# One in four high-part casts of an attention layer moved from ScalarE to VectorE

**Profile.** How to read it: one execution, slowest core, us unless ns; L and a number is a source line. 1 busy time by engine, 2 the same in 40 slices (tenths; PEclk the granted TensorE clock), 3 DMA queues, 4 the chain that set the end, 5 groups by cost and what they waited for, 6 DMA issues and landing times.

```text
span 1334.5 us, 30516 instructions
## 1 busy us (share of the span) xinstructions
PE 1067.7 (80%) x11431; PEld 706.6 (53%) x11431; DVE 1070.0 (80%) x2450; ACT 755.0 (57%) x1410; POOL 723.7 (54%) x799
## 2 busy tenths in 40 slices
PE   5840599990599999559998639989889899986998
PEld 2520499970333333437886516656666655653555
DVE  7889577757899999587896699999998576669784
ACT  4436433330499999324442449999999433325432
POOL 5797677757101230023343269989988647771461
PEclk9975799995755555768999855555555799997999
DMA  9952355543099999327783249999998211110000
GB/s 357 403 236 86 92 126 130 130 139 95 4 200 192 191 194 200 83 68 179 207 207 103 56 94 163 164 157 171 167 167 145 73 45 59 48 49 24 24 25 32
DMA packets 397826, 176.30 MB, mean 132 GB/s; under 512 B 360817, under 2 KB 379505, under 8 KB 395249
## 3 DMA queue, kind: packets, MB, share of 16 engines
q1 hardware_dynamic: 391584, 158.78, 51.9%
q0 software_dynamic: 4800, 13.11, 3.2%
q10 hardware_dynamic: 1296, 2.48, 0.6%
HBM read 63.04 MB, written 22.81 MB: 64 GB/s over the span
## 4 chain that ended last, share of the span: by engine, by line
PE 38%; DVE 21%; ACT 13%; issue 13%; POOL 8%; DMA 6%; ACTq 0%; SPq 0%; POOLq 0%; DVEq 0%
PE s_all L1096 24%; PE bank L1096 4%; ACT arena L1962 4%; POOL ffbuf L868 2%; ACT arena L1907 2%; PE s_all L1314 2%; PE s_all L1507 2%; PE bank L1314 1%; ACT s_all L1951 1%; DVE xt_lo L2080 1%; DVE stats L2059 1%; POOL c_lo L1001 1%; DVE ffbuf L2424 1%; PE s_all L1103 1%; ACT arena L1759 1%
## 5 line engine op out<-in xcount | busy, mean ns | idle before, releaser
L1096 PE MATMUL s_all<-xt_hi,arena 128*96 128x128 f16 (+2 forms) x1448 | 201.2, 276 | 11.3 <-DVE ffbuf L2424 5.8
L1907 ACT ACTIVATE arena<-s_all,small 128x1024 int16<-128x1024 f32 x128 | 154.0, 1204 | 8.3 <-DVE small L2592 5.4
L1507 PE MATMUL s_all<-arena 32*128 32x512 f16 x256 | 130.1, 610 | 10.4 <-ACT arena L1907 9.2
L1096 PEld LDWEIGHTS s_all<-xt_hi,arena 128*128 128x128 f16 (+1 forms) x1448 | 104.8, 106 | 61.6 <-DVE xt_lo L2080 5.9
L1962 ACT ACTIVATE arena<-ffbuf,small 128x256 f32<-128x256 f32 x256 | 114.4, 496 | 22.4 <-DVE small L2671 22.4
L1103 PE MATMUL s_all<-zeros 128*128 128x512 f16 x124 | 39.4, 480 | 106.0 <-DVE moments L2065 57.7
L788 POOL TENSOR_TENSOR arena<-arena,ws_col 128x768 f16<-128x768 f32 (+1 forms) x36 | 50.3, 1398 | 135.5 <-PE bank L1096 120.8
L893 POOL DMA_INDIRECT arena<-rows,slot_misc x24 | 27.8, 1157 | 173.1 <-DVE slot_misc L2226 161.8
L1573 PE MATMUL s_all<-arena 32*128 32x256 f16 x512 | 86.9, 399 | 35.2 <-DVE small L2671 31.9
L1096 PE MATMUL s_all<-arena 128*96 128x96 f16 (+4 forms) x1260 | 103.7, 248 | 7.4 <-DVE arena L2430 4.4
L1096 PEld LDWEIGHTS s_all<-arena 128*96 128x96 f16 (+4 forms) x1260 | 84.8, 115 | 29.3 <-issue 9.7
(11 more groups left out here) (414 smaller groups left out, 2886.9 us busy)
## 6 DMA issues: line engine op xcount, KB each, us to landing
arena<-in_w_pairs SPq DMA_DIRECT2D x16, 1024.0 KB, 9.8
arena<-in_w_experts SPq DMA_DIRECT2D x48, 320.0 KB, 4.4
arena<-in_w_blocks SPq DMA_DIRECT2D x36, 384.0 KB, 3.1
slots<-zeros SPq DMA_DIRECT2D x1, 8064.0 KB, 32.0
outs<-xn SPq DMA_DIRECT2D x63, 128.0 KB, 2.0
arena<-in_w_attn SPq DMA_DIRECT2D x4, 512.0 KB, 10.1
arena<-arena SPq DMA_TRANSPOSE x91, 3.3
x<-in_x_in SPq DMA_DIRECT2D x2, 512.0 KB, 4.6
```

The costliest lines, as they stand in the source:

```text
L1096: m = nc.tensor.matmul(outp, lhs, rhs, start=(first and n == 0), stop=(last and n == len(steps) - 1), skip_group_check=True)
L1507: m = nc.tensor.matmul(bank[2 * (n % S2_BUFS) + h][:, :], turned2[s][0][r:r + 32, i * P:(i + 1) * P], turned2[s][1][r:r + 32, h * HALF:(h ...
L1907: nc.scalar.activation(p2_pair[j % P2_PAIRS][:, first:first + T].bitcast(I16), s2[n % S2_BUFS], ACT.Exp, bias=small[:, 1, s * L2_UNITS + v ...
```

**Starting point.**

| What | Value |
|---|---|
| median of 3 runs | 1334.95 us (1334.15 to 1339.55) |
| profiled execution: its own time, its span | 1336.36 us, 1334.5 us |
| PE busy | 1067.7 us, 80% |
| VectorE busy | 1070.0 us, 80% |
| ScalarE busy | 755.0 us, 57% |
| GpSimd busy | 723.7 us, 54% |
| mask operations of layer 4's attention (line 2671) | start from 764.3 to 1030.9 us |

**Task.**

```python
q, k, v = [split_heads(y) for y in (hidden @ Wq, hidden @ Wk, hidden @ Wv)]   # 32 heads of 8
q = q * cos + rotate_half(q) * sin
k = k * cos + rotate_half(k) * sin
scores = jnp.einsum('bhqd,bhkd->bhqk', q, k) * inv_sqrt_d + attention_mask
w = jax.nn.softmax(jnp.maximum(scores, finfo.min), axis=-1)
attn_output = jnp.einsum('bhqk,bhkd->bhqd', w, v)
a_scores = jnp.einsum('bhqd,bhkd->bhqk', q, a_k) * inv_sqrt_d
a_scores = jnp.tanh(gate) * jax.nn.softmax(a_scores, axis=-1)
attn_output = attn_output + jnp.einsum('bhqk,bhkd->bhqd', a_scores, a_v)
...
return attn_output @ Wo
```

**Modification.** Of every four units n, n % 4 == 1 is now cast by ScalarE, n % 4 == 3 by VectorE (`high_part`), and the two even ones by GpSimd. VectorE issues the cast of unit n - 1 behind the maxima of unit n. GpSimd's `low_part` waits for the cast's semaphore of the engine that made it. The list of semaphores is changed to make room for the new one: two that were not used are left out.

```diff
--- before.py
+++ after.py
@@ -500,6 +500,7 @@
         a4_q2t = [sem(f"a4_q2t{j}") for j in range(2)]
         a4_hi = sem("a4_hi")
         a4_hia = sem("a4_hia")
+        a4_hid = sem("a4_hid")
         a4_lo = sem("a4_lo")
         land4 = [sem(f"land4{j}") for j in range(Y1_BUFS)]
         a4_as = sem("a4_as")
@@ -543,8 +544,8 @@
 
         G = {}
         for l in ATTN_LAYERS:
-            for name in ("sums", "s", "nb", "exp", "pv", "free", "chain", "ot", "oh", "ol", "y") + \
-                        (("staged", "pool", "tp", "te") if l == 2 else ()):
+            for name in ("sums", "s", "exp", "pv", "free", "ot", "oh", "ol", "y") + \
+                        (("nb", "staged", "pool", "tp", "te") if l == 2 else ("chain",)):
                 G[l, name] = sem(f"g{l}_{name}")
 
         def whole(k):
@@ -565,11 +566,19 @@
 
         def act_casts(n):
 
-            return n % 2 == 1
+            return n % 4 == 1
 
         def n_act_casts(n):
 
-            return (n + 0) // 2
+            return (n + 2) // 4
+
+        def dve_casts(n):
+
+            return n % 4 == 3
+
+        def n_dve_casts(n):
+
+            return n // 4
 
         def n_whole(k):
 
@@ -995,9 +1004,11 @@
                         pool.wait_ge(land4[j % HL_PAIRS], stored1(j % HL_PAIRS) + 16 * (j // HL_PAIRS))
                     if act_casts(n):
                         pool.wait_ge(a4_hia, n_act_casts(n) + 1)
+                    elif dve_casts(n):
+                        pool.wait_ge(a4_hid, n_dve_casts(n) + 1)
                     else:
                         nc.gpsimd.tensor_copy(hl[:, 0:HALF], p).then_inc(a4_hi, 1)
-                        pool.wait_ge(a4_hi, n + 1 - n_act_casts(n))
+                        pool.wait_ge(a4_hi, n + 1 - n_act_casts(n) - n_dve_casts(n))
                     nc.gpsimd.tensor_tensor(hl[:, HALF:2 * HALF], p, hl[:, 0:HALF], ALU.subtract).then_inc(a4_lo, 1)
 
                 def adapter_maximum(m):
@@ -2694,6 +2705,14 @@
                                             .rearrange("p t (h d) -> p t h d", h=HPG),
                                             t_o[:, 0:tiles], t_o[:, tiles:], ALU.add).then_inc(G[4, "free"], 1)
 
+                def high_part(n):
+                    dve.wait_ge(G[4, "exp"], n + 1)
+                    j = n // 2
+                    if j >= HL_PAIRS:
+                        dve.wait_ge(land4[j % HL_PAIRS], stored1(j % HL_PAIRS) + 16 * (j // HL_PAIRS))
+                    nc.vector.tensor_copy(p4_hl[n % (2 * HL_PAIRS)][:, 0:HALF], p4[n % P4_BUFS].rearrange("p h k -> p (h k)")
+                                          ).then_inc(a4_hid, 1)
+
                 def adapter_low(k):
                     if not whole(k):
                         j = n_split(k)
@@ -2713,10 +2732,13 @@
                             rotate(qn, first + 4 * (n - 2), first + 4 * n)
                         if n >= LOW_LAG:
                             adapter_low(n - LOW_LAG)
+                        if n and dve_casts(n - 1):
+                            high_part(n - 1)
                         if g and u == 4:
                             normalise(g - 1, 0)
                         if g and u == 12:
                             normalise(g - 1, 1)
+                high_part(L4_ALL - 1)
                 for k in range(L4_ALL - LOW_LAG, L4_ALL):
                     adapter_low(k)
                 for half in range(2):
```

**Forecast.** ScalarE bound layer 4's attention at 31.64 of 31.90 us a group; VectorE would then bind at 30.12 + 4 x 0.42 = 31.8 us, leaving the group about as long. Forecast 1334 us, between 1326 and 1347.

**Outcome.** Run time stayed within half a per cent, up by 0.38%.

| | before | after |
|---|---|---|
| median | 1336.24 us (20 runs) | 1342.32 us (20 runs) |
| after / before | | 1.0038, 95% interval 1.0025 to 1.0051 |
| span of the profiled execution | 1334.5 us | 1337.7 us |
| first to last start of the mask operations of layer 4 | 764.3 to 1030.9, 266.6 us | 762.2 to 1034.4, 272.2 us |

The account below looks back on a forecast made before the run.

Parts of the forecast that it names:

- ScalarE bound the stage, and the bound would move to VectorE: Layer 4's attention, 765 to 1035 us: ScalarE busy 31.64 of 31.90 us a group; after the change VectorE binds at 31.8.
- ScalarE would fall to 29.5 us in a group: Same stage: four of eight casts a group leave ScalarE, each holding it 0.53 us, so it falls to about 29.5 us.
- Four casts of 0.42 us on VectorE, 31.8 us in a group, no change: Same stage: VectorE's 30.12 us plus 4 x 0.42 makes 31.8 us, so a group is about as long as before.
- the rival that had the hold: Same stage: casts held while GpSimd works, 0.43 us more each, 1348 us; slower by over 0.5% had chance 0.25.
- The way to the other side, casts held up while GpSimd works: VectorE's SBUF casts: 0.43 us more each, 33.5 us a group, 1348 us; slower by over 0.5% had chance 0.25.
- A gain needs casts near 0.35 us and no waits of VectorE for ScalarE: VectorE in the stage: condition for a gain; faster by over 0.5% had chance 0.22.
- The later low part is hidden: Unit 3's low part comes about one unit later; GpSimd's idle 2.4 us and the transposes' lead should mostly hide it.

**Why the prediction was right in its bound and wrong in VectorE's sum.**

**Main cause.** The four casts of a group moved the bound of layer 4's attention from ScalarE to VectorE, and VectorE's SBUF-to-SBUF operations are held there while a GpSimd subtraction or cast runs. The new casts take 653 ns on average where an unhindered one takes 411, and the normalising additions, which were not changed, 785 where they took 295. With GpSimd's own instructions cut from 512 to 32 columns the changed kernel takes 0.9952 of the time before (0.9935 to 0.9970), where it takes 1.0038 without the cut; the same cut leaves the kernel before at 1.0015 (0.9998 to 1.0032). So the holds cost 0.86%, some 11 us, and with most of them gone the changed kernel is 6 us faster than the kernel before.

**ScalarE bound the stage, and the bound would move to VectorE: right.** ScalarE was busy for 31.64 of 31.90 us and is now at 28.5 to 28.9; VectorE went from 30.1 to 31.8 of 31.9.

**ScalarE would fall to 29.5 us in a group: right.** 28.5 to 28.9 us in 31.9 is about 29.5 to 29.9 in the 33.06 us that a group takes now.

**Four casts of 0.42 us on VectorE, 31.8 us in a group, no change: this is the step that failed.** The estimate was half of one 128x1024 cast of 695 ns, with a fixed part of 0.07 us that came from no row. As the length of an unhindered cast it was good: the shortest is 411 ns, and with GpSimd's work cut the median is 423. But that 695 ns cast had run while GpSimd did no work on data, only issued indirect DMAs. In the stage GpSimd is busy for 29.5 of 31.9 us, and the casts averaged 653 ns: 4 x 0.23 = 0.9 us more in a group. The sum also held nothing for the normalising additions, the two SBUF-to-SBUF operations of a group that were there already: 2 x 0.49 = 1.0 us more. Of these 1.9 us the group shows 33.06 - 31.8 = 1.3. Over half of the missing 0.6 us is overlap: the instruction behind a cast starts some 0.08 us before the cast's listed end, so a cast kept VectorE for 0.57 us on average, and an unhindered one for about 0.34. The remainder is in VectorE's other operations, which became a few ns shorter each. The time was forecast at 1334 us, no change, and came out 0.38% above the kernel before. That 1342.32 us lies within the range of 1326 to 1347 is luck: the range allowed for casts of up to 0.69 us, but the sum had no hold in it and nothing for the additions, and the rival that had the hold was priced outside the range.

The additions had been as exposed before the change and had escaped by timing. In the kernel before, with GpSimd at 92%, each of the stage's additions started within 0.05 us of a subtraction's end, beside GpSimd's small operations, and took 0.29 or 0.30 us:

```profile
928.83 1.16 POOL L1001 TENSOR_TENSOR c_lo<-arena,c_lo 128x512 f16<-128x512 f32 x1
...
929.99 0.30 DVE L2693 TENSOR_TENSOR xn<-arena 128x128 f32<-128x128 f32 x1
```

After the change eight of fourteen started 0.22 us into a subtraction.

**The way to the other side, casts held up while GpSimd works: this is what happened.** It had been priced at 0.43 us for each cast, 33.5 us in a group and 1348 us. Measured were 0.24 us for each cast and 0.49 for each addition, 33.06 us and 1342. The reason for a hold was in the trace before: a subtraction of two SBUF tiles (line 2430) took 1114 ns on average where one of the same size with an input from PSUM took 687. That GpSimd makes this difference shows in the same trace: at 1073.60 us, with GpSimd idle, that subtraction took 0.68 us, and at 1112.89 us, half a microsecond into a GpSimd subtraction, 1.70. It was kept as a rival only, although the stage had GpSimd at over 90%.

The Trainium skill says in "SBUF — State Buffer", section "🔬 SBUF: two separate sides", that VectorE and GpSimd share one pair of SBUF ports, and that a VectorE operation in a two-port mode, or one with two SBUF inputs against a GpSimd operation that reads SBUF, and the GpSimd operation shut each other out for a whole instruction. The trace agrees for GpSimd's subtractions: the cast from 927.51 us ended 0.29 us after GpSimd's subtraction, and the two-input addition from 929.06 us 0.14 us after the next one, while neighbours with a PSUM input kept their lengths. It does not agree for every GpSimd operation: in the kernel before, the two-input subtraction of line 2430 at 38.78 us started 0.52 us into a GpSimd multiplication of an SBUF tile by a constant (line 789), which ran from 38.26 us for 1.49 us by the profile, and took its unhindered 0.68 us.

**A gain needs casts near 0.35 us and no waits of VectorE for ScalarE: nearly right.** With GpSimd's work cut the casts' listed length was 0.42 us at the median and 0.47 on average, a cast kept VectorE for 0.38 us on average up to the next instruction's start, VectorE had no wait to speak of, and there was a gain of 0.48%.

**The later low part is hidden: no loss by it shows.** VectorE is idle for only 0.4% of the stage, so what comes late elsewhere can hardly lengthen it.

**What the cast costs is not its columns.** With the cast cut to 8 of 512 columns the kernel still took 1.0026 of the time before; without any cast on VectorE 0.9938. So 0.9% hangs on an operation of about 160 ns, held to 439 on average, and on the additions, 871 ns on average with it and 504 without (median 292). How it divides between casts and additions is open: putting the additions one unit later left them at 743 ns and the time at 1.0047.

**What to carry to other kernels.**

Before work is moved to VectorE, look at what GpSimd does in that stage: an operation from SBUF to SBUF can be counted at its length from a quiet stretch only where GpSimd is quiet. Here the casts took 1.6 times that, beside a GpSimd that was busy for 90% of the stage, mostly with subtractions and casts. Count too the operations already there that can be held, because a change shifts the two engines against each other: here an untouched addition went from 0.29 to 1.09 us in eight of fourteen places. And when two engines stand at 99% and 94% of a stage, moving 2 us from one to the other gains at most the small difference, so holds of the size seen here turn it into a loss.

**What the runs showed of the hardware that had not been expected.**

- A VectorE cast of 8 columns, 159 ns at its shortest, took up to 977 ns beside GpSimd's 1.16 us subtractions: the wait does not shrink with the operation.
- The hold works both ways: GpSimd's operation on 128x8 behind the casts (line 1024) went from 261 to 347 ns on average in the stage.
- Reading and writing every second column cost a 128x512 cast from f32 to f16 only 37 ns at its shortest (448 for 411). "VectorE: DVE Perf Modes" of the Trainium skill, section "What auto-detection actually checks", lets the engine take the two-port mode where a single source and the destination are in SBUF and their outermost dimensions are even or equal. The stepped cast is such a one, and its 448 ns fit.
